# An attention and mixture-of-experts layer on one core: where the row maxima are computed, and how the Q and K strips are filled

**Profile.** One profiled execution on the slowest core, in us unless ns is written; L12 is line 12 of the kernel. 1 busy time (PEld: TensorE's weight loads), 2 busy tenths in 40 slices (PEclk: granted clock), 3 DMA queues, 4 the chain that ended last, 5 costly groups with the idle time before them and its releaser, 6 DMA issues.

```text
span 941.0 us, 19766 instructions
## 1 busy us (share of the span) xinstructions
PE 809.3 (86%) x7149; PEld 583.5 (62%) x7149; DVE 624.5 (66%) x1238; ACT 493.5 (52%) x800; POOL 363.3 (39%) x368
## 2 busy tenths in 40 slices
PE   5678889888999899989989998998999999976874
PEld 4654675755857567675757666585775857554433
DVE  7875646866567655566656665664668877786683
ACT  4315557355665555636565564646556565632463
POOL 3274110056476002754505010103627072426754
PEclk9558999979999899999999999999999999995577
DMA  5779964846646457585655648375674857552122
GB/s 169 234 219 290 284 197 160 259 139 173 177 150 181 135 141 202 148 225 171 176 154 160 191 126 205 108 181 148 189 217 126 243 178 178 165 125 74 45 51 89
DMA packets 109822, 159.49 MB, mean 169 GB/s; under 512 B 20016, under 2 KB 60592, under 8 KB 109728
## 3 DMA queue, kind: packets, MB, share of 16 engines
q1 hardware_dynamic: 83120, 106.42, 39.3%
q10 hardware_dynamic: 18416, 35.02, 13.6%
q0 software_dynamic: 8192, 16.79, 6.3%
HBM read 94.87 MB, written 65.36 MB: 170 GB/s over the span
## 4 chain that ended last, share of the span: by engine, by line
PE 51%; DVE 18%; issue 13%; DMA 6%; POOL 5%; ACT 3%; SPq 2%; ACTq 1%; POOLq 0%; DVEq 0%
PE ab_ps L1465 14%; PE c_ps L1452 13%; PE ab_ps L1419 7%; DVE mx L1016 6%; POOL xs_dram L542 5%; PE s_ps L1406 3%; PE s_ps L1380 2%; PE ab_ps L1262 2%; DVE o_sb L1038 2%; DMA xs_dram<-prob 2%; PE ab_ps L1429 1%; PE ab_ps L1264 1%; PE ab_ps L1263 1%; PE ab_ps L1369 1%; PE c_ps L1380 1%
## 5 line engine op out<-in xcount | busy, mean ns | idle before, releaser
L728 ACT ACTIVATE prob<-s_ps 128x1024 f32<-128x1024 f32 x251 | 248.6, 1024 | 145.0 <-PE s_ps L1406 144.9
L1016 DVE TENSOR_REDUCE mx<-s_ps 128x4 f32<-128x1024 f32 x160 | 187.6, 1215 | 41.0 <-PE s_ps L1380 40.9
L721 ACT ACTIVATE h<-c_ps,w_buf 128x256 f32<-128x256 f32 x340 | 136.5, 471 | 148.5 <-PE c_ps L1452 148.3
L1452 PE MATMUL c_ps<-xgT,w_buf 128*128 128x256 f32 x680 | 168.7, 392 | 28.0 <-issue 15.8
L1465 PE MATMUL ab_ps<-w_all,h 128*128 x1360 | 176.3, 285 | 10.5 <-DVE mT L1024 5.6
L1465 PEld LDWEIGHTS ab_ps<-w_all,h 128*128 128x128 f32 x1360 | 164.6, 198 | 18.3 <-issue 16.4
L1452 PEld LDWEIGHTS c_ps<-xgT,w_buf 128*128 128x128 f32 x680 | 125.1, 194 | 50.6 <-issue 21.9
L1419 PE MATMUL ab_ps<-prob,V 128*16 128x256 f32 x2048 | 148.0, 410 | 8.1 <-ACT prob L728 3.9
L542 POOL DMA_INDIRECT xs_dram<-xn,dest x128 | 123.9, 968 | 53.7 <-issue 37.6
L558 POOL DMA_INDIRECT yg<-y_dram,dest x128 | 122.8, 959 | 42.6 <-issue 37.2
L570 POOL TENSOR_TENSOR num<-num,rden 128x512 f32<-128x512 f32 x15 | 19.1, 1271 | 292.4 <-DMA rden<-r_dram 292.4
(11 more groups left out here) (172 smaller groups left out, 864.9 us busy)
## 6 DMA issues: line engine op xcount, KB each, us to landing
w_buf<-wrec SPq DMA_DIRECT2D x85, 322.0 KB, 4.7
q_dram<-q_hl SPq DMA_DIRECT2D x48, 256.0 KB
k_dram<-k_hl SPq DMA_DIRECT2D x48, 256.0 KB, 2.7
Ks<-k_dram ACTq DMA_DIRECT2D x64, 192.0 KB
Qs<-q_dram ACTq DMA_DIRECT2D x60, 192.0 KB
xg<-xs_dram SPq DMA_DIRECT2D x85, 128.0 KB, 4.2
y_dram<-ysb SPq DMA_DIRECT2D x85, 128.0 KB
xs_dram<-yg ACTq DMA_DIRECT2D x10, 512.0 KB, 6.9
```

Source lines behind the costliest of these rows:

```text
L721: nc.scalar.activation(h[:, q % 2, c, :], c_ps[:, c // 2, c % 2 * TS:(c % 2 + 1) * TS], ACT.Gelu, bias=w_buf[:, q % WB, B1 + c:B1 + c + 1] ...
L728: nc.scalar.activation(prob[:, n % PSLOTS], soft_banks(b, n), ACT.Exp, scale=SCALE).then_inc(exp_done, 1)
L1016: nc.vector.tensor_reduce(mx[:, 2 * s:2 * s + 2, 4 * g + j:4 * g + j + 2].rearrange("p u j -> p j u"), banks.rearrange("p j (u k) -> p j u ...
L1452: last = nc.tensor.matmul(c_ps[:, c // 2, c % 2 * TS:(c % 2 + 1) * TS], w_buf[:, q % WB, c * P:(c + 1) * P], xgT[:, q % 2, :], start=True, ...
```

**Timings so far.**

| what | value |
|---|---|
| median of 3 executions | 938.51 us (935.77 to 947.02) |
| profiled execution: its own time, its span | 942.74 us, 941.0 us |
| busy: PE, DVE, ACT, POOL | 809.3, 624.5, 493.5, 363.3 us |
| chain that ended last, by engine | PE 51%, DVE 18%, issue 13%, DMA 6% |
| max units: VectorE's reduction | 1215 ns each in `s_ps` (x160), 1220 ns in `c_ps` (x96) |
| exponential of a softmax unit on ScalarE | 1024 ns (x251) |
| Q and K parts to memory | 2 x 48 transfers of 256 KB |
| strips from memory | 64 (K) and 60 (Q) transfers of 192 KB |

**Reference program.**

```python
def _layernorm(x, axis=-1, eps=1e-05): ...
def _L0_attn_ref(x, ...):                       # x: (32, 256, 128), 16 heads of 8
    q = (x @ Wq + bq)                           # split into heads
    k = ((x @ Wk + bk) @ Wl + bl)
    v = ((x @ Wv + bv) @ Wl + bl)
    attn = softmax(q @ k^T * scale)             # 256 x 256 for each head and sequence
    return (attn @ v) @ Wo + bo
def _L0_ffn_ref(x, ...):                        # 8 experts, 128 -> 512 -> 128, the best 2 of each token
    logits = (x @ gate_w + gate_b) / 0.9        # softmax over the best 2
    out = sum over the 2 of gate * (gelu(x @ w1[e] + b1[e]) @ w2[e] + b2[e])
    return layernorm(out) * ln_g + ln_b
xn = _layernorm(x)
return x + _L0_attn_ref(xn, ...) + _L0_ffn_ref(xn, ...)
```

**Modification.** Blocks 5 to 14 have no early units any more: all 16 max units run in their own max half, in pairs, two pairs in its first step and one in each of the six others. In the softmax halves of blocks 4 to 13 `c_ps` is thereby free, and is the third score buffer; scores are computed two units at a time. The second half of these blocks' maxima is turned at unit 1 of the softmax half, not at the end of the max half. In all blocks the strips are filled from the split Q and K directly, 12 transfers of 64 KB each for Q and K, K's issued by SyncE and Q's by ScalarE; for most blocks this takes place in steps 3 to 6 instead of 1 to 4. Some of the expert outputs' mixing and norm is moved between halves and blocks.

```diff
 STEPS = 7
 PAIR_AT = (0, 2, 3, 4, 5)
-RECIP_AT, STRIPS_AT = 3, 1
-LAST = NB - 1
+OWN_AT = (0, 0, 1, 2, 3, 4, 5, 6)
+RECIP_AT = 3
+LAST, HELPED = NB - 1, 4
 EARLY, EARLY_AT = (0, 2, 4, 1, 3, 5), (1, 3, 5, 8, 10, 12)
 AHEAD = (0, 1, 2, 3)
-V_AT, TURN_AT, Q_AT, K_AT, WO_AT = 0, 2, 6, 9, 12
+V_AT, SIDE_AT, TURN_AT, Q_AT, K_AT, WO_AT = 0, 1, 2, 6, 9, 12
...
-COMBINE = {("M", 6): (0,), ("M", 7): (1,), ("M", 8): (2,), ("M", 9): (3,), ("M", 11): (4, 5), ("M", 12): (6, 7),
-           ("M", 13): (8, 9), ("M", 14): (10, 11), ("S", 14): (12,), ("S", 15): (13, 14, 15)}
-MIX_STEPS = ((1, 2, 3), (3, 4, 5))
-MIX_AT = {("S", 14): ((4, 6, 8),), ("S", 15): ((0, 1, 2), (3, 4, 5), (6, 7, 8))}
-NORM_M = 14
+COMBINE = {("S", 5): (0,), ("S", 6): (1,), ("S", 7): (2,), ("S", 8): (3,), ("M", 11): (4,), ("S", 11): (5,), ("M", 12): (6,),
+           ("S", 12): (7, 8), ("M", 13): (9,), ("S", 13): (10,), ("M", 14): (11,), ("S", 14): (12,), ("S", 15): (13, 14, 15)}
+MIX_STEPS = ((1, 2, 3),)
+MIX_AT = {("S", 12): ((1, 4, 7), (8, 10, 13)), ("S", 14): ((4, 6, 8),), ("S", 15): ((0, 1, 2), (3, 4, 5), (6, 7, 8))}
+MIX_ALONE = ((4, 8, 13),)
+NORM_S, NORM_M = 2, 14
...
-MT_STEPS = (2, 6)
+def has_early(b):
+    return 0 < b <= HELPED or b == LAST
+
+
+def three_buffers(b):
+
+    return not has_early(b + 1)
+
+
+def mT_steps(b):
+
+    return (2, 6) if has_early(b) else (3,)
+
+
+def strips_at(b):
+
+    return 1 if has_early(b + 1) else 3
...
     if b == 0 or b >= LAST:
         return {}
+    if not has_early(b):
+        return {at: tuple(n for i, a in enumerate(OWN_AT) if a == at for n in (2 * i, 2 * i + 1)) for at in OWN_AT}
...
-    if b >= NB:
+    if b >= NB or not has_early(b):
...
-        q_dram = dram("q_dram", [4, 24, PL, BLK + 16])[:, :, :, 0:BLK]
-        k_dram = dram("k_dram", [4, 24, PL, BLK + 16])[:, :, :, 0:BLK]
...
         def soft_banks(b, n):
-            if b < NB - 1:
+            if not three_buffers(b):
                 return s_ps[:, n % 2]
             return c_ps[:, :, :] if n % 3 == 2 else s_ps[:, n % 3]
...
-            def store_hl(strips, t, src, stored):
-                for c in range(3):
-                    sp.dma_start(strips[:, 8 * c:8 * c + 8, :, :].rearrange("j r g n -> (r g) j n"),
-                                 t[:, src[c], :].bitcast(F32)).then_inc(stored, 16)
-
-            def store_q(b):
-                sp.wait_ge(q_split, 2 * b + 2)
-                if b > 0:
-                    sp.wait_ge(qk_loaded, STRIPS * b)
-                store_hl(q_dram, q_hl, (0, 0, 1), q_stored)
-
-            def store_k(b):
+            def load_k(b, j):
                 sp.wait_ge(k_split, 2 * b + 2)
...
-                store_hl(k_dram, k_hl, (0, 1, 0), k_stored)
-
-            def load_first_q():
-                sp.wait_ge(q_stored, 48)
-                for j in range(4):
-                    sp.dma_start(Qs[32 * j:32 * j + 24, 0, :, :].bitcast(F32), q_dram[j]).then_inc(qk_loaded, 16)
+                if b >= 2:
+                    sp.wait_ge(soft_scored, UNITS * (b - 1))
+                for c, src in enumerate((0, 1, 0)):
+                    sp.dma_start(Ks[32 * j + 8 * c:32 * j + 8 * c + 8, b % 2, :, :].bitcast(F32),
+                                 k_hl[j:P:4, src, :].bitcast(F32)).then_inc(k_in[b % 2], 16)
...
+                    if strips_at(b) <= i < strips_at(b) + 4:
+                        load_k(b + 1, i - strips_at(b))
...
+                if b > 0 and not has_early(b):
+                    store_m(b, 1)
+                    load_m(b, 1)
...
-                if b + 2 < NB:
-                    store_q(b + 2)
-                    store_k(b + 2)
...
-            def load_qk(b, j):
-                if j == 0:
-                    act.wait_ge(q_stored, 48 * b + 48)
-                    act.wait_ge(k_stored, 48 * b + 48)
-                    if b >= 2:
-                        act.wait_ge(soft_scored, UNITS * (b - 1))
-                for strips, src in ((Qs, q_dram), (Ks, k_dram)):
-                    act.dma_start(strips[32 * j:32 * j + 24, b % 2, :, :].bitcast(F32), src[j]).then_inc(qk_loaded, 16)
-
-            def load_first_k():
-                act.wait_ge(k_stored, 48)
-                for j in range(4):
-                    act.dma_start(Ks[32 * j:32 * j + 24, 0, :, :].bitcast(F32), k_dram[j]).then_inc(qk_loaded, 16)
+            def load_q(b, j):
+                act.wait_ge(q_split, 2 * b + 2)
+                if b >= 2:
+                    act.wait_ge(soft_scored, UNITS * (b - 1))
+                for c, src in enumerate((0, 0, 1)):
+                    act.dma_start(Qs[32 * j + 8 * c:32 * j + 8 * c + 8, b % 2, :, :].bitcast(F32),
+                                  q_hl[j:P:4, src, :].bitcast(F32)).then_inc(q_in[b % 2], 16)
...
-                    if 0 < b < LAST and STRIPS_AT <= i < STRIPS_AT + 4:
-                        load_qk(b + 1, i - STRIPS_AT)
+                    if 0 < b < LAST and strips_at(b) <= i < strips_at(b) + 4:
+                        load_q(b + 1, i - strips_at(b))
...
-                    dve.wait_ge(q_stored, 48 * b)
+                    dve.wait_ge(q_in[(b - 1) % 2], STRIPS * ((b - 1) // 2 + 1))
...
+                    if i == NORM_S:
+                        for c in COMBINE.get(("S", b - 1), ()):
+                            normalize(c)
...
+                    if n == SIDE_AT and b > 0 and not has_early(b):
+                        take_mT(b, 1, b_ps)
...
-                if b == NB - 1 and n >= 3:
+                if three_buffers(b) and n >= 3:
                     pe.wait_ge(exp_done, b * UNITS + n - 2)
-                elif b == NB - 1 and n == 2:
-                    pe.wait_ge(max_done, NB * UNITS)
+                elif three_buffers(b) and n == 2:
+                    if b == 0:
+                        pe.wait_ge(z_ready, 8)
+                    elif b < NB - 1:
+                        pe.wait_ge(gelu_done, FC * FIRST[b + 1])
+                    else:
+                        pe.wait_ge(max_done, NB * UNITS)
                 elif n >= 2:
...
-                    if i == MT_STEPS[0]:
+                    if i == mT_steps(b)[0]:
                         b_free = make_mT(b, 0, b_ps, b_free)
-                    if i == MT_STEPS[1]:
+                    if i in mT_steps(b)[1:]:
                         a_free = make_mT(b, 1, a_ps, a_free)
                     for m in units.get(i, ()):
-                        if m < len(EARLY) + 2:
+                        if not has_early(b) and m < 2:
+                            pe.wait_ge(exp_done, (b - 1) * UNITS + UNITS - 2 * m)
+                        elif has_early(b) and m < len(EARLY) + 2:
...
-                    if b < NB - 1 and n + 2 < UNITS:
+                    if not three_buffers(b) and n + 2 < UNITS:
                         soft_scores(b, n + 2)
-                    if b == NB - 1 and n % 2 == 0 and n + 2 < UNITS:
+                    if three_buffers(b) and n % 2 == 0 and n + 2 < UNITS:
                         soft_scores(b, n + 2)
                         soft_scores(b, n + 3)
...
-                        up(first_tile, (max_done, (b + 1) * UNITS + len(EARLY)))
+                        if three_buffers(b):
+                            up(first_tile, (exp_done, b * UNITS + UNITS - 1))
+                        else:
+                            up(first_tile, (max_done, (b + 1) * UNITS + len(EARLY)))
...
+                    if n == SIDE_AT and b > 0 and not has_early(b):
+                        b_free = make_mT(b, 1, b_ps, b_free)
```

More of the change, by code:

```diff
@@ L280, in build @@
         strips_set, ones_stored = sem("strips_set"), sem("ones_stored")
-        q_stored, k_stored, qk_loaded = sem("q_stored"), sem("k_stored"), sem("qk_loaded")
+        q_in, k_in = ([sem(f"{t}_in{i}") for i in range(2)] for t in "qk")
         max_scored, soft_scored, max_done = sem("max_scored"), sem("soft_scored"), sem("max_done")
@@ L305, in build @@
         WREC_DMAS = 16 * 3
-        STRIPS = 16 * 8
+        STRIPS = 16 * 12
         LN1, MIX = 3, 5
@@ L423, in max_half @@
                 for i in range(1, STEPS):
-                    for side in range(2):
-                        if i == MT_STEPS[side]:
+                    for side, at in enumerate(mT_steps(b)):
+                        if i == at:
                             store_m(b, side)
@@ L430, in max_half @@
                         load_num(b - 1)
-                    if i == MT_STEPS[0] + 1:
+                    if strips_at(b) <= i < strips_at(b) + 4:
+                        load_k(b + 1, i - strips_at(b))
+                    if i == mT_steps(b)[0] + 1:
                         load_m(b, 0)
@@ L438, in max_half @@
                         load_r(b - 1)
-                load_m(b, 1)
+                if has_early(b):
+                    load_m(b, 1)
             def soft_half(b):
@@ L471, in _ @@
             load_x(1)
-            store_q(0)
-            store_k(0)
-            load_first_q()
+            for j in range(4):
+                load_k(0, j)
```

(26 more changed lines are left out.)

**Effect.** The kernel now needs 15.6% more time.

The changed kernel takes 1085.53 us (median of 4, 1082.01 to 1088.33), the kernel before 937.15 us beside it: 1.156 times as long, 95% interval 1.148 to 1.163. The profiled execution took 1086.12 us, its span is 1084.4 us. That is 148 us more, far above the range and the other way than forecast.

A forecast was written before the change was run, and what follows sets the result against it. TensorE was taken to bound both halves. Softmax half -4.0 and max half +3.3 us gave -0.7 us per block, -7 us in ten blocks; another -6 us at start and end made 925 us, between 905 and 947 us.

The forecast's parts named there:

- TensorE bounds both halves.: Both halves, kernel before: TensorE busy 22.72 of 25.60 us (max half) and 25.08 of 27.40 us (softmax half) at full clock.
- The trip of Q and K through memory: Dropping it, with some mixing earlier, gains 6 us at start and end; in the max half 0.5 us per block.
- Softmax half, -4.0 us: Softmax half: paired scores take less TensorE time, early units' waits go; about 23 us, 4 us gained per block.
- Max half, +3.3 us: Max half: waits for first and last pairs' maxima and two more pairs, less some savings; net loss 3.3 us per block.
- The strongest way to the other side: Max half: VectorE carries 25.4 us, as much as TensorE; 4 us more per block, 965 us; slower by over 2% given 0.11.
- The up product's wait: Max half: 15.8 us in ten blocks, taken for late weights; a third counted as gone, 0.5 us per block.

**Why the prediction was wrong.**

The change made the kernel 148 us slower, 1085.5 against 937.2 us, because TensorE, which was nearly full at full clock, now stands idle in every max half of blocks 5 to 13 (the half in which the row maxima and the expert tiles are computed) and runs at half clock after many of the stands. Over these nine blocks its idle time rose from 40 to 123 us, and the same matmuls took 487 in place of 450 us at a mean clock of 0.88 in place of 1.00. Two parts of the change do this, and either alone is enough: filling the strips of Q and K from SBUF (83 us, by running the rest of the change without it), and the rest, which is the new order of the max units with the moved mixing and norm (64 us, the time of that run above the kernel before). With the old order put back and the direct strips kept, the profiled execution was 53 us longer than before, so by estimate some 30 of the 83 us come only where both meet.

**"TensorE bounds both halves."** Right for the kernel before, but used wrongly: an engine that is busy for nine tenths of the time at full clock loses through every new wait in its path, and I looked for matmul time to save.

**The trip of Q and K through memory was counted as pure gain, -6 us at the start and the end and 0.5 us per block.** This is the largest failed step: I did not cost the new transfers. What the runs showed in its place is a loss of 83 us. Bytes fell from 159 to 134 MB, and still the strips cost 18 us at the start (the first tile began at 110.4 in place of 92.1 us; with the strips through memory and all else of the change, at 92.3 us), and the other 65 us behind it. The end became 6 us longer, with the strips through memory as well (behind the last tile copy 121.8 and 121.6 us, 115.9 before). Twelve K transfers per block went to SyncE's queue, in the very steps in which it issues the tiles, the weights and the row of maxima. Twelve idle transfers of 2 KB added there to the kernel without direct strips cost 20 us; cutting the real ones of blocks 2 to 15, K's and Q's, to 2 KB gave back 41 us of the 148 (most of the new Q and K is then left out of the strips). So issue and data both count. The row of maxima, which the first softmax scores need, shows how: in blocks 5 to 13 its load went out 13.3 us behind its store on average, behind six K issues, against 9.7 us with the strips through memory, and landed 4.7 to 10.5 us later in the eight loads on the chain, against 2.0 to 2.6 us behind transfers of 2 KB. TensorE waited 66 us for it between 300 and 950 us. Taking one such wait away made another: with the first half of the row loaded earlier the second half was late (1067.6 us), and with K's transfers in the softmax half the split of the next K waited for them (1081.0 us).

The Trainium skill, "DMA: Bandwidth & Descriptors", section "Issuing engines are not separate DMA queues", calls the time to initiate a DMA "usually small relative to the DMA itself". One issue of about 0.7 us is shorter than the 2.0 us and more in which the row's load landed here, but issues add up where one queue works them off in order: twelve per block cost 20 us in all. The Trainium skill, "DMA: Bandwidth & Descriptors", section "Why a DMA increments its semaphore by 16 and not by 1", says that a transfer from these queues runs on the largest number of the 16 DMA engines that divides the slowest dimension of both its sides, and on the lowest-numbered ones. By it a strip transfer, 8 rows on one side and 32 on the other, would use 8, and the four-row load of the maxima 4 among them. The slow landing agrees with that; no run here shows which engines were used.

**Softmax half, -4.0 us, as scores in pairs take less of TensorE and the early units leave.** Mechanism right, size wrong. Pairs do share the array (eight matmuls in 0.52 us, four in 0.50 us). But with the layout alone (all of the change but the direct strips) the softmax halves of blocks 5 to 12 took 27.5 us on average, from the first scores to the end of the last weighing (probabilities times V), against 27.0 us before; with the clock largely kept up by extra matmuls, 26.2 us: a gain of 0.8 us. The weighings now wait for VectorE's copy of `o_sb` out of the one bank: their idle time was 22.8 us over the span with the layout alone, 17.9 us of it for that copy, and 8.1 us in all before. So part of the gain turned into a new wait; that it came because TensorE has less to do between two weighings is argued and not shown.

**Max half, +3.3 us, for two new waits on VectorE's maxima and two more pairs.** Direction and causes right, size too small (its terms as written add up to 3.4 us). The stand between the first two pairs and the one ahead of the softmax scores are in the traces (1.5 + 0.6 us, and 1.6 us in 4). With the layout alone the max halves of blocks 5 to 13 took 33.1 us on average against 27.5 us, 5.6 us more; with the stands filled by extra matmuls 32.2 us. One cause was not in the sum at all: the moved norm of the expert outputs now stands in VectorE's queue in block 6's max half and waits for GpSimd, 5.4 us with the layout alone and 7.7 us with the filled stands, and TensorE waits behind it for the turned maxima. That half took 39.8 and 41.1 us, against 30.6 us before; in the run with K's transfers in the softmax half, where this wait did not occur, it took 32.3 us. So part of what is put down to the order of the units here is the moved norm's; no run separates them.

**The clock was left out of the sum.** No term priced what follows a stand. With the layout alone the granted clock fell to 0.50, the level of 1.2 GHz, 14 times in blocks 5 to 13, for 85 us in all; one of the two longest falls, behind the last pair's maxima of block 8, lasted some 14 us. The kernel before had a single short fall there. Matmuls on constants, put into the stands, left 3 falls in place of 14, raised the nine blocks' clock from 0.92 to 0.98 and took 21 us off the time, a third of the layout's 64 us, though TensorE had more to do. The Trainium skill, "TensorE: Matmul & The Clock Gate", section "HAM oscillation — how this bites in real kernels", describes waits between bursts of matmuls that throttle the clock so that the next burst starts slowly; the trace of that run agrees, with 0.50 in the windows behind the stand. Not every stand did it: the kernel before stood twice for 3.1 us ahead of an up product, and its clock fell behind one of the two.

**The strongest way to the other side, both engines waiting for each other in every step, 965 us.** Wrong in kind: in the max half read, the steps in the middle ran without such stands. The loss lies at the two ends of the max half, in the DMA queue and in the moved norm.

**The up product's wait, taken for late weights, a third of it gone because Q and K no longer pass through memory.** The reason was wrong. The wait, 15.8 us before, went wholly with the layout alone, where Q and K still pass through memory (0.9 us), and stayed with the direct strips alone (19.4 us). It weighs little.

What stays open: how the start's 18 us divide between issue and data, how the layout's loss divides between the order of the max units and the moved mixing and norm, and what the 4.2% that the layout with filled stands still takes above the kernel before (980.9 us) is in detail.

**What to carry to other kernels.**

Before a transfer is replaced by a shorter route, count its issues on the queue that will carry them, and look at what stands behind them in that queue: fewer bytes with more issues and fewer rows each can make a small, urgent transfer late. Where TensorE is nearly full at full clock, price every new stand twice, as the wait and as the half clock that may follow it. Work that is moved to another place of an engine's queue brings its own waits along, and what stands behind it waits too. And follow a gain to the next wait: pairing the scores saved matmul time, and a copy through one bank took it back.

**What the runs showed that I had not expected.**

- With the layout alone, 1.6 us of standing in 4 us was followed by some 14 us at a clock of 0.50; the kernel before had two unbroken stands of 3.1 us in the nine blocks, and its clock fell, briefly, behind only one of them.
- Work that nobody needs made the kernel with the layout alone faster: 132 more matmul instructions in nine blocks, 21 us less.
- A 16 KB load took up to 10.5 us from issue to landing behind transfers of 64 KB within SBUF, and about 2 us behind as many transfers of 2 KB.
